# One core, dense adjacency kernel: layer-norm variance of h by a two-column product, early order of work, and order of two kinds of products

**Profile.** How to read it: one execution, slowest core, us unless ns; L and a number is a source line. 1 busy time by engine, 2 the same in 40 slices (tenths; PEclk the granted TensorE clock), 3 DMA queues, 4 the chain that set the end, 5 groups by cost and what they waited for, 6 DMA issues and landing times.

```text
span 1109.5 us, 42005 instructions
## 1 busy us (share of the span) xinstructions
PE 1060.6 (96%) x16560; PEld 685.2 (62%) x16560; DVE 884.8 (80%) x1494; ACT 653.1 (59%) x1614; POOL 60.4 (5%) x138
## 2 busy tenths in 40 slices
PE   7889999999999978999999999999899999999996
PEld 6565666666666656666666666666555565655654
DVE  4989999999999975477887878787777667667675
ACT  2776778787878743323232332323267778778785
POOL 2000000000000001101010110101011000000000
PEclk9999999999999999999999999999999999999998
DMA  9999999999999606788989898998470495444301
GB/s 273 351 335 318 358 361 361 363 362 362 363 361 366 232 26 192 251 284 258 313 272 309 275 309 281 286 290 277 95 144 1 95 222 114 95 95 95 71 0 24
DMA packets 266954, 261.84 MB, mean 236 GB/s; under 512 B 26220, under 2 KB 266900, under 8 KB 266900
## 3 DMA queue, kind: packets, MB, share of 16 engines
q1 hardware_dynamic: 265936, 260.97, 77.4%
q10 hardware_dynamic: 964, 0.15, 0.1%
HBM read 232.25 MB, written 27.53 MB: 234 GB/s over the span
## 4 chain that ended last, share of the span: by engine, by line
PE 90%; ACT 4%; DVE 3%; issue 2%; ACTq 0%; POOL 0%; DVEq 0%; POOLq 0%
PE ps L498 31%; PE ps L540 25%; PE ps L720 8%; PE ps L751 7%; PE ps L753 7%; PE ps L553 7%; PE ps L491 1%; ACT at L983 1%; PE ps L524 1%; ACT work L839 1%; PE ps L477 1%; PE ps L727 1%; PE ps L664 1%; PE ps L689 0%; ACT ez L794 0%
## 5 line engine op out<-in xcount | busy, mean ns | idle before, releaser
L1079 DVE STREAM_TRANSPOSE at<-nat 128x1024 f32<-128x1024 f32 x380 | 436.8, 1209 | 44.8 <-PE ps L553 42.2
L498 PE MATMUL ps<-nat,ez 128*64 128x256 f32 x3200 | 357.9, 382 | 3.6 <-issue 2.9
L540 PE MATMUL ps<-at,xT 32*64 32x512 f32 x3840 | 336.4, 596 | 1.3 <-issue 1.3
L540 PE MATMUL ps<-at,tv 32*64 32x512 f32 x1280 | 325.0, 596 | 0.0
L498 PEld LDWEIGHTS ps<-nat,ez 128*64 128x64 f32 x3200 | 230.2, 137 | 117.8 <-issue 10.0
L983 ACT ACTIVATE at<-ps 128x512 int16<-128x512 f32 (+1 forms) x480 | 218.1, 528 | 64.5 <-PE ps L753 64.2
L1390 DVE CAST wr<-at 128x512 fp32r<-128x512 bf16 (+1 forms) x480 | 171.0, 387 | 82.3 <-ACT at L983 60.5
L839 ACT ACTIVATE work<-at 128x1280 bf16<-128x1280 f32 x154 | 193.3, 1256 | 0.5
L828 ACT ACTIVATE xT<-tv 32x128 f32<-32x128 f32 x480 | 147.5, 307 | 38.6 <-DVE tv L1242 31.4
L553 PEld LDWEIGHTS ps<-at,xT 32*64 32x64 f32 x3840 | 122.4, 131 | 58.8 <-issue 55.9
L540 PEld LDWEIGHTS ps<-at,xT 32*64 32x64 f32 x3840 | 117.6, 131 | 40.3 <-issue 40.0
(11 more groups left out here) (145 smaller groups left out, 651.8 us busy)
## 6 DMA issues: line engine op xcount, KB each, us to landing
nat<-in_adj SPq DMA_DIRECT2D x390, 512.0 KB, 7.1
mask_t<-hT SPq DMA_DIRECT2D x80, 320.0 KB, 6.9
nat<-mask_t SPq DMA_DIRECT2D x64, 320.0 KB, 6.9
at<-mask_t SPq DMA_DIRECT2D x16, 320.0 KB, 10.2
xa<-in_x SPq DMA_DIRECT2D x5, 256.0 KB, 4.8
ez<-xb SPq DMA_DIRECT2D x16, 80.0 KB, 2.2
out_x<-xa SPq DMA_DIRECT2D x16, 80.0 KB, 2.0
W<-in_L_gnn_W_u ACTq DMA_DIRECT2D x2, 16.0 KB, 3.8
```

The costliest lines, as they stand in the source:

```text
L498: return mm(tacc[h * F:(h + 1) * F, 0:PW], ez[:, k, :], nat[:, k, :], start=opens, stop=(k >= K - 2), skip_group_check=True)
L540: last = mm(hacc[h * F:(h + 1) * F, q * BANK:(q + 1) * BANK], x_of_quadrant(par_, q, x, j), cols[:, h, :, :], start=(first and c == 0), st ...
L1079: V.transpose(quad[par_][:, :, GK * grp:GK * (grp + 1), :].rearrange("p c k a -> p k c a"), nat[:, GK * grp:GK * (grp + 1), :].rearrange(" ...
```

**Starting point.**

| | before |
|---|---|
| time, median of three | 1108.93 us |
| profiled execution, its own time | 1111.18 us |
| its span in the trace | 1109.5 us |
| mean granted TensorE clock | 0.988 of full speed |
| busy: PE / VectorE / ScalarE / GpSimd | 96% / 80% / 59% / 5% |
| chain that ended last, by engine | PE 90%, ACT 4%, DVE 3%, issue 2% |
| its largest parts | first products L498 31%, main products L540 25%, extra products L553 7% |
| DMA moved, first 14 slices of 40 (27.7 us each) | 273, 351, 335, 318, 358, 361, 361, 363, 362, 362, 363, 361, 366, 232 GB/s |

**Task.**

```python
def _layernorm(x, axis=-1, eps=1e-05):
    return (x - mean(x)) / sqrt(var(x) + eps)          # over the 64 columns

# layer 0
u = par_u[0] * par_u[1] * (diag_u[:, None] * ego_u @ W_u) + ego_u    # rows 0..2047
i = par_i[0] * par_i[1] * (diag_i[:, None] * ego_i @ W_i) + ego_i    # the others
e = concatenate([u, i])
h = adj @ (adj.T @ e)
out = (h - mean(h)) * rsqrt(var(h) + LN_EPS) * ln_gamma + ln_beta + x
# layer 1
deg = adj.sum(axis=0) + 1.0
dinv = where(deg > 0, rsqrt(deg), 0.0)
z = dinv[:, None] * (x @ W)
out = relu(dinv[:, None] * (adj.T @ z + z) + b)
# layer 2: 1 - 0.1 x - 0.01 * sum(x * (A @ x));  layer 3: decayed sums over the last 100 neighbours

x = _layernorm(x + layer_0(x, adj))
x = _layernorm(x + layer_1(x, adj))
x = _layernorm(x + layer_2(x, adj))
x = _layernorm(x + layer_3(x, adj))
```

**Change tried.** At the start the loads of x alternate with the first loads of the matrix, the factors' loads are issued by GpSimd, the weights' loads do not wait for zeros, ScalarE runs one copy early, and VectorE transposes two groups before it makes e. e is made with its mean over the 64 columns removed (weights and x both multiplied with the centering matrix), so h comes out mean-free; h's variance is then the sum of the squared transposed h by a product with a 128 x 2 matrix (`over_halves`, 1/64 in one half of each column). ScalarE sums five of the first panel's eight column blocks for the degrees before the second panel and three after it has cleared an accumulator. In every panel the extra products 1 to 7 come by halves between the halves of main products 4 to 7. The stage between the passes takes the inverse root of h's variance for the last four groups together.

```diff
-    EXTRA_AT = [1, 4, 4, 5, 5, 6, 6, 7]
+    FROM = 4
+    EXTRA_HALVES = [(i, h) for i in range(1, JP * XS) for h in range(2)]
...
-            for b in range(NB):
-                load_x(b)
...
+            load_x(0)
+            load(0, 0)
+            load(0, 1)
+            load_x(1)
+            load_x(2)
+            load(0, 2)
+            load_x(3)
+            load_x(4)
+            for grp in range(3, NG):
...
-            pool.memset(W2[:, :, :], 0.0).then_inc(made_zero, 1)
+            pool.memset(sm[:, 0, 0:1], 0.0).then_inc(first_zero, 1)
+            pool.wait_ge(first_zero, 1)
+            pool.memset(W2[0:F, :, F:P], 0.0).then_inc(made_zero, 1)
+            pool.wait_ge(made_zero, 1)
+            pool.memset(W2[F:P, :, 0:F], 0.0).then_inc(made_zero, 1)
+            pool.wait_ge(made_zero, 2)
...
+            pool.dma_start(dg[0:KU, :], diag_u.rearrange("(k p) -> k p", p=P)).then_inc(in_factors, 16)
+            pool.dma_start(dg[KU:K, :], diag_i.rearrange("(k p) -> k p", p=P)).then_inc(in_factors, 16)
+            for n, v in enumerate((par_u, par_i)):
+                pool.dma_start(par[:, 2 * n:2 * n + 2],
+                               v.rearrange("(a n) -> a n", a=1).broadcast_to([P, 2])).then_inc(in_factors, 16)
...
-                    last = quad_adds(s, par_, c, first, False)
-                    if c == BACK_AT:
-                        pe.wait_ge(tacc_clear[s], back_of + 1)
-                    blocks = [i for i in range(C) if EXTRA_AT[i] == c]
-                    if c == EXTRA_AT[1]:
-                        pe.wait_ge(back_clear[s], back_of + 1)
-                    if blocks:
-                        last = extra_adds(s, par_, blocks, first, False)
-                    if c == BACK_AT:
-                        back_turned(s, back_of)
+                    for h in range(2):
+                        last = quad_adds(s, par_, c, first, False, (h,))
+                        if c == BACK_AT and h == 1:
+                            pe.wait_ge(tacc_clear[s], back_of + 1)
+                            last = extra_adds(s, par_, (0,), first, False)
+                            back_turned(s, back_of)
+                        if (c, h) == (FROM, 0):
+                            pe.wait_ge(back_clear[s], back_of + 1)
+                        slot = 2 * ((c - FROM) * 2 + h)
+                        for i, half in (EXTRA_HALVES[slot:slot + 2] if c >= FROM else []):
+                            last = extra_adds(s, par_, (i,), first, False, (half,))
...
-                        turn_group(s, 0)
+                        turn_group(s, 0) if s else norm_group(0)
...
-                pe.wait_ge(centerg_ready, 1)
-                turned(bank_of(0)[:, 0:P], centerg[:, :]).then_inc(turned_g, 1)
                 pe.wait_ge(xc_out, NB)
                 back_turned(0, 0)
-                pe.wait_ge(turned_g_out, 1)
-                mm(bank_of(1)[:, 0:P], center[:, :], turned_gamma, start=True, stop=True).then_inc(centered_g, 1)
                 later_panels(0)
-                last_adds(0, 4)
+                pe.wait_ge(centerg_ready, 1)
+                pe.wait_ge(over_ready, 3)
+                last_adds(0, 5)
...
+            def variance_of_h(b):
+                pe.wait_ge(sq_ready[0], b + 1)
+                for q in range(4):
+                    at_ = max(b - 1, 0) * KB + 2 * q
+                    last = mm(hvar[min(b, 1)][:, at_:at_ + 2], ez_flat[:, b * BANK + q * P:b * BANK + (q + 1) * P], over_halves[:, :],
+                              start=True, stop=True, skip_group_check=True)
+                last.then_inc(hvar_done, 1)
+            def product_with_gamma(b):
+                pe.wait_ge(hT_ready[0], 1 if b == 0 else 3)
+                if b:
+                    pe.wait_ge(hT_ready_v[0], 2)
+                for q in range(4):
+                    last = mm(norm_bank(b)[:, q * P:(q + 1) * P],
+                              hT[:, b * BANK + q * P:b * BANK + (q + 1) * P], centerg[:, :], start=True, stop=True)
+                last.then_inc(hg_back, 1)
+            def norm_group(b):
+                product_with_gamma(b)
+                variance_of_h(b)
...
-                users = b * KB < KU
-                pe.wait_ge(in_Wu if users else in_Wi, 16 * 2)
-                project_x(0, b, bank_of(b), 0 if users else 1)
-                if b == 0:
-                    pe.wait_ge(consts, 10)
+                if b < 2:
+                    pe.wait_ge((in_Wu, in_Wi)[b], 16 * 2)
+                    turned(bank_of(2 + b)[:, 0:P], W2[:, b, :]).then_inc(Wt_done, 1)
+                pe.wait_ge(xT_ready[0], b + 1)
                 if b >= 2:
                     pe.wait_ge(xc_out, b - 1)
                 for q in range(KB // 2):
                     last = mm(turn[b % 2][:, q * P:(q + 1) * P], xT[b % 2][:, q, :], center[:, :], start=True, stop=True)
                 last.then_inc(xc_done, 1)
+                if b < 2:
+                    pe.wait_ge(Wt_out, b + 1)
+                    mm(bank_of(NB - 1)[:, b * P:(b + 1) * P], Wt[:, b, :], center[:, :], start=True,
+                       stop=True).then_inc(Wc_done, 1)
+                users = b * KB < KU
+                pe.wait_ge(Wc_out, 1 if users else 2)
+                for q in range(KB // 2):
+                    last = mm(bank_of(b)[:, q * P:(q + 1) * P], xT[b % 2][:, q, :], W2[:, 0 if users else 1, :],
+                              start=True, stop=True)
+                last.then_inc(xw_done[0], 1)
                 if b == 0:
                     pe.wait_ge(in_factors, 16 * 4)
                     turned(tacc[:, 0:K], dg[0:K, :]).then_inc(dg_done, 1)
             first_pass()
             add_degrees()
-            turn_group(0, 1)
+            product_with_gamma(1)
+            for b in range(1, NB):
+                variance_of_h(b)
+            for b in range(2, NB):
+                product_with_gamma(b)
             for b in range(NB):
-                if b + 2 < NB:
-                    turn_group(0, b + 2)
                 turn_x(1, b, b, xb, norm_bank(b))
...
-                act.wait_ge(h_back[0], b + 1)
-                src = turn[b % 2][:, :].rearrange("p (q h f) -> p h q f", q=4, h=2)
-                for k in range(KB):
-                    last = nc.scalar.activation(ez[:, b * KB + k, :], src[:, k // 4, k % 4, :], ACT.Square,
-                                                accum_out=sm[:, 1, b * KB + k:b * KB + k + 1])
-                last.then_inc(sq_ready[0], 1)
+                act.wait_ge(hT_ready[0], 1 if b == 0 else 3)
+                if b:
+                    act.wait_ge(hT_ready_v[0], 2)
+                nc.scalar.activation(ez_flat[:, b * BANK:(b + 1) * BANK], hT[:, b * BANK:(b + 1) * BANK],
+                                     ACT.Square).then_inc(sq_ready[0], 1)
 
             def squares_of_w(b):
 
                 act.wait_ge(cen_ready, b + 1)
-                nc.scalar.activation(junk, hg[b % 2], ACT.Square).then_inc(sq_ready[1], 1)
+                act.wait_ge(hvar_done, b + 1)
+                nc.scalar.activation(ez[:, b * KB:(b + 1) * KB, :], wb[b % 3], ACT.Square).then_inc(sq_ready[1], 1)
...
+                if isinstance(p, int) and p == 1:
+                    degrees(0, 0, EARLY_DEG, C)
...
-            act.wait_ge(made_zero, 1)
-            for w, semaphore, i in ((W_u, in_Wu, 0), (W_i, in_Wi, 1)):
+            def load_weight(i, w, semaphore):
                 for h in range(2):
                     act.dma_start(W2[h * F:(h + 1) * F, i, h * F:(h + 1) * F], w).then_inc(semaphore, 16)
-                if i == 0:
-                    act.dma_start(dg[0:KU, :], diag_u.rearrange("(k p) -> k p", p=P)).then_inc(in_factors, 16)
-                    act.dma_start(dg[KU:K, :], diag_i.rearrange("(k p) -> k p", p=P)).then_inc(in_factors, 16)
-                    for n, v in enumerate((par_u, par_i)):
-                        act.dma_start(par[:, 2 * n:2 * n + 2],
-                                      v.rearrange("(a n) -> a n", a=1).broadcast_to([P, 2])).then_inc(in_factors, 16)
-            for i, v in ((1, beta), (0, gamma)):
-                act.dma_start(rows[:, i, :], v.rearrange("(a n) -> a n", a=1).broadcast_to([P, F])).then_inc(in_beta, 16)
+            load_weight(0, W_u, in_Wu)
+            act.wait_ge(first_zero, 1)
+            nc.scalar.activation(sm[:, 1, 0:1], sm[:, 0, 0:1], copy)
+            load_weight(1, W_i, in_Wi)
             act.wait_ge(ident_ready, 2)
...
+            for i in range(2):
+                if i == 0:
+                    turned_out(0, 0, bank_of(0))
+                act.wait_ge(Wt_done, i + 1)
+                nc.scalar.activation(Wt[:, i, :], bank_of(2 + i)[:, 0:P], copy).then_inc(Wt_out, 1)
+                act.wait_ge(Wc_done, i + 1)
+                nc.scalar.activation(W2[:, i, :], bank_of(NB - 1)[:, i * P:(i + 1) * P], copy).then_inc(Wc_out, 1)
+                if i == 0:
+                    turned_out(0, 1, bank_of(1))
+                    centered_out(0)
...
```

(203 more changed lines are left out.)

6 lines of the change are left out of this document (1 added, 5 removed).

**Estimate beforehand.** TensorE, 96% busy and carrying 90% of the chain, was taken to bound the kernel almost everywhere; 3.5 + 1 + 2 = 6.5 us less gave 1102.5 us from 1108.9, expected between 1096.5 and 1108.0 us.

**After the run.** The kernel now needs 1.6% more time.

The changed kernel took 1126.75 us (median of four executions, 1123.43 to 1129.69), the kernel before 1108.67 us. The ratio is 1.0164, 95% interval 1.0144 to 1.0185: slower by 18 us, where 6.5 us less was forecast. The profiled execution took 1129.69 us and spans 1127.6 us in the trace, 18.1 us more than before. TensorE is still 96% busy; in the chain its extra products grew from 7% to 9% of a longer span, while its main products fell from 25% to 22%.

A forecast was written before the change was run, and what follows sets the result against it.

The forecast's parts named there:

- hiding seams: Steady panels: alternating halves saves at most 0.1 us a panel over 38 panels, taken as 1 us in all.
- The other side that was named: Each of 38 panels: alternation idles one column half, 0.25 us each, 9.5 us lost, 1112 us; chance of slower 0.11.
- the likeliest case: Whole kernel: 6.5 us less, from 1108.9 to 1102.5 us; chance of faster 0.79.
- the steady term: Steady panels: main products take 0.86 us, extra ones 0.44 us; alternating gains only 1 us in all.
- The start: First panels: shorter accumulator wait, 3.1 us to win, plus earlier e, mostly swallowed by DMA; 3.5 us in all.
- leave the wait for the accumulator: Start, accumulator cleared at 47.99 us: three moved degree sums take about 3.8 us off, 3.1 us to win.
- the earlier start of e: First products at 22.51 us: helps by perhaps 2 us, mostly swallowed because DMA moves 350 GB/s there.
- Between the passes: Stage between the passes: last products, ending at 438.03 us, come some 2 us earlier.
- small squares leave the path: Between the passes: sixteen squares of 1.75 us per group give way to one square and weight-load-sized products.
- VectorE then paces the groups: Between the passes, after the common variance: groups come at about 4 us instead of 6.
- the common wait: Between the passes: four later groups wait for one common variance, delaying the first of them by 4 to 5 us.

**Why the prediction was wrong.**

**The main cause.** The order of the products cost 13 to 14 us of the 18 us. With the old order put back into the changed kernel the time fell from 1126.75 to 1112.98 us; with the new order alone in the kernel before it rose from 1109.04 to 1122.40 us, ratio 1.0117 (1.0089 to 1.0146). The forecast took a gain of 1 us in all from hiding seams, on the ground that the durations of main and extra products add up to the same columns. That term is the step that failed: nothing was gained there, and 13.7 us were lost. The columns do add up, but TensorE is handed products in one order. The traces fit a half of the array that can hold one product that runs and one that waits; the next one for that half stops the stream, and the other half gets nothing until it is taken. The old order gives both halves the same product at the same time, so neither holds up the other. The new one puts two products for different halves between the halves of a main product, and the panel grew from 18.03 to 18.39 us, 0.36 us in 38 panels, 13.7 us. That the issue order alone can hold up a half was shown with an order that left the sequence in each half as it was and only issued half by half: 1178.75 us, 69.7 us more, and in its trace the other half's main product starts 0.03 us after the first extra product in each turn looked at. How the 0.36 us of the change itself divide between held-up products and late weight loads was not separated.

The Trainium skill, page "TensorE: Matmul & The Clock Gate", section "Step-by-step: what each phase is for", says that only weight loads are pulled ahead and that "The MATMULs themselves stay in program order". By that rule the other half's main product cannot go ahead of the two extra products issued before it. The trace of the half-by-half order agrees for the first of them (240.36 us, and 240.39 us for the main product) and not for the second, which starts at 240.59 us: the wait is there, but the starts of different halves are not in program order.

**The other side that was named.** The forecast did name this loss as the strongest way to a slower kernel, with 0.25 us in each of 38 panels and 1112 us. The mechanism was right and the size near (0.36 us), but a slower kernel was given a chance of only 0.11, and the loss no weight in the likeliest case. Its 1112 us also kept all the gains of the forecast, which did not come. The two durations that carried the steady term (0.86 us for eight main products, 0.44 us for two sets of extra ones) showed two halves in step, and nothing about halves out of step.

**The start.** Forecast: 3.5 us won, as three of eight degree sums leave the wait for the accumulator at 48 us (3.1 us of the sum) and e starts earlier. The wait did shrink, from 3.1 us to 0.5 and 0.6 us for the two accumulators, but e did not start earlier. The second block of x, now behind two loads of the matrix, landed at 9.36 us, and the first product with the matrix began at 26.16 us instead of 22.51 us (24.17 us in the run with the old product order). In mid pass that run stood 0.2 us ahead of the kernel before: the 3.5 us came to 0.2. The step that failed is "the earlier start of e"; no row was given for it, and the new place of x in the queue was left out. With all of x loaded first, as before, and the old product order, the first product with the matrix began at 22.04 us and the trace was 2.3 us ahead in mid pass (206.73 against 209.05 us), so the shorter wait is worth something where x is not late. The time (1112.92 us) could not be told from 1112.98 us.

**Between the passes.** Forecast: 2 us won, since small squares leave the path, the two-column products are the size of weight loads, and VectorE then paces the groups at about 4 us instead of 6, which was to outweigh a delay of 4 to 5 us from the common wait. Counted from the end of the last extra products of pass 0 to the end of the first products that begin pass 1, the stage took 45.2 us in the kernel before and 44.0 us in the run with only the order changed. It took 48.7 us in the changed kernel, 47.4 us with the old product order, and 48.9 us with x first besides: some 2 to 5 us longer, where it was to be shorter. Two things were mis-sized. The first is the two-column products: the four later variances took 6.63 us, 1.66 us each, where the first took 0.80 us at a granted clock of 1.00. Theirs was 0.50. TensorE had stood for 2.5 us before them, but the gap is not the whole cause: with TensorE kept busy the clock fell to 0.50 some 2 us into them, and they took 4.85 us; that run's time was 1112.60 us. The second is what the groups win back. With the old product order z of the first group came 3.3 us later than before (420.25 against 416.95 us), but from the first to the last z it took 17.0 us where it had taken 18.4 us, so a group came every 4.3 us where it had come every 4.6 us, not 6: 1.3 us were won back. (The small squares were eight for each group, with two records each, and not sixteen.) With the common wait split in two and two of the products with gamma moved back, the stage took 44.8 us and the kernel 1110.39 us, ratio 1.0008 (0.9990 to 1.0027).

**The sum.** The trace of the changed kernel is 7.8 us behind that of the kernel before as the last extra products of pass 0 end (400.60 against 392.80 us): 6.8 us from the order in 19 panels and 1.0 us that is left for the start. The stage between the passes adds 3.4 us and the order in the 19 panels of pass 1 another 6.9 us. That makes 18.1 us, and the spans differ by 18.1 us. The same reckoning leaves 0.6 us at the start in the run with only the order changed, so half of the 1.0 us need not be the start.

**What to carry to other kernels.**

Where products run side by side in parts of the array, as here, the issue order is a resource of its own: give each part equal work in step, and do not put a second waiting product for one part ahead of the first for another. A term that is "only reordering" deserves a run, or a look at how the parts' starts follow one another, before it is set to zero. Putting small steps together into one common wait is worth it only if what is put together is short at the clock that will be granted there.

**What the runs showed of the hardware.**

- A half of the array kept waiting by issue order alone took 1.87 us for a column block that needs 1.30 us (69.7 us in the kernel), with the same products in each half.
- The granted clock fell from 1.00 to 0.50 some 2 us into a group of two-column products of 128 x 128 weights, with no gap before them and with TensorE counted as busy 2.00 of 2.00 us.
- At the granted clock of 0.50 such a group of four products took 1.66 us, at 1.00 it took 0.80 us: its time doubled as the clock halved.
